# Another order of the work inside a slot, on five engines, and some steps one slot earlier or later

### What does this kernel compute?

```python
# second attention, on y = layernorm(x), context c
Qc, Kc, Vc = y @ Wq_c.T + bq_c, y @ Wk_c.T + bk_c, y @ Wv_c.T + bv_c
Ks, Qs, Vs = c @ Wk_s.T + bk_s, c @ Wq_s.T + bq_s, c @ Wv_s.T + bv_s
char2sub = softmax(Qc @ Ks.T * scale) @ Vs           # 128 x 77 probabilities
sub2char = interp(softmax(Qs @ Kc.T * scale) @ Vc)   # 77 x 128, spread to 128 tokens
gate = sigmoid(concat([char2sub, sub2char]) @ Wg.T + bg)
x = x + gate * char2sub + (1 - gate) * sub2char
# last block, on y = layernorm(x): each of 8 experts takes the 33 best tokens of a sequence
scores = softmax(y @ router_w.T)
gate_vals, sel = top_k(scores.T, 33)
h = gelu(y[sel] @ w1 + b1)
x = x + scatter_add((h @ w2 + b2) * gate_vals, sel)
```

### What does the change do?

Each engine's loop is written as a flat list of steps with their d or k, by a helper `group_at(t, d)`, which gives the group whose d falls into slot t. Steps that were one call are now two (`x_lin`, `x_scores`, `x_probs`, `x_out`, `x_max`, `x_norm`, `x_exp`). No instruction of arithmetic is added or taken away; semaphores stay the same but for one wait more (`x_self` waits for the copy of Vc). What moves:

- PE: `shared` now stands first in a slot; of the attention, Vc goes from d = 6 to 7, s2 from 8 to 9, `x_out` (now `x_cross`, `x_self`) from 14 to 15; the interpolation stands last in slot 12. `gather` goes to k = 3 to 10, after `gated`; `back` to 32 to 39, `place` to 35 to 42.
- ACT: the copy of Qc goes from d = 7 to 6, of Kc to 8, both behind the gelus of the slot; the first `x_exp` from 10 to 9, the second to 11; `cs` from 15 to 14; `ot` one step later, `ys` one earlier; `shared` behind most of the slot.
- DVE: `xe` and `oh` one step later; the first `put` from 40 to 37; `r_exp` from 27 to 26, `r_top` from 29 to 30; the first `x_norm` from 11 to 10; `x_add` and `val` of the context behind `shared`; `tk_copy` from the slot's start to directly before `r_cut`.
- POOL: `og` one step earlier and first in the slot, ahead of `ln_scale`. SP: the store of an even group at 40, of an odd one at 44.

```diff
+def group_at(t, d, parity=None):
+    g, r = divmod(t - d, 12)
+    return [g] if r == 0 and 0 <= g < NG and parity in (None, g % 2) else []
...
@@ act @@
-            def x_exp(g):
+            def x_exp(g, j):
...
-                    if d == 7:
-                        lin(g, "qc", 5, x["QC"], 512, bqc)
-                        lin(g, "kc", 6, x["KC"], 512, bkc)
...
-                    if d == 10:
-                        x_exp(g)
+                for u, k in esteps(t):
+                    if k in range(6, 14):
+                        ot(u, k - 6)
+                    if k in range(13, 29):
+                        he(u, (k - 13) // 2, (k - 13) % 2)
...
+                for g in group_at(t, 6):
+                    lin(g, "qc", 5, DS[g % 2]["QC"], 512, bqc)
...
+                for g in group_at(t, 14):
+                    x_copy(g, "cs", 5, DS[g % 2]["CS"])
+                for g in group_at(t, 8):
+                    lin(g, "kc", 6, DS[g % 2]["KC"], 512, bkc)
...
+                for g in group_at(t, 9):
+                    x_exp(g, 0)
+                for g in group_at(t, 11):
+                    x_exp(g, 1)
@@ pe @@
+                for u, k in esteps(t):
...
+                    if k in range(4, 12):
+                        gated(u, k - 4)
...
+                    if k in range(32, 40):
+                        back(u, k - 32)
+                    if k in range(3, 11):
+                        gather(u, k - 3)
@@ dve @@
-                    if d == 32 and g % 2:
-                        tk_copy(g // 2)
...
+                for g in group_at(t, 20):
+                    x_add(g)
+                for g in group_at(t, -8):
+                    L.wait_ge(p_kqv, context_count(g, 2))
+                    val(7, DS[g % 2]["VS"], C, "bv_s", v_va)
...
+                for g in group_at(t, 32, 1):
+                    tk_copy(g // 2)
...
+                for g in group_at(t, 32, 1):
+                    r_cut(g // 2)
+                for g in group_at(t, 20):
+                    L.wait_ge(*xv(g, "xo"))
+                    ln_stats(LNE, g, grp(XO, g))
...
+                for g in group_at(t, 30, 1):
+                    r_top(g // 2)
```

More of the change, by code:

```diff
@@ L1607, in dve @@
             for t in range(SLOT0, SLOTS + 1):
[L1608 to L1629 removed]
+                for g in group_at(t, 26):
+                    le(g)
@@ L1661, in experts_out @@
+                for g in group_at(t, 1):
+                    L.wait_ge(v_cb, 8 * g + 8)
+                    ln_stats(LNX, g, grp(XO, g))
+                for g in group_at(t, 3):
+                    L.wait_ge(d_sc, 16 * 2 * NB)
+                    ln_apply(LNX, g, grp(XB, g), grp(XO, g))
+                for g in group_at(t, 10):
+                    x_norm(g, 0)
         def experts_out(L, e, k):
```

346 lines of the change are left out of this document (156 added, 190 removed).

### What did one profiled run look like?

One profiled execution on the slowest core, in us unless ns is written; L12 is line 12 of the kernel. 1 busy time (PEld: TensorE's weight loads), 2 busy tenths in 40 slices (PEclk: granted clock), 3 DMA queues, 4 the chain that ended last, 5 costly groups with the idle time before them and its releaser, 6 DMA issues.

```text
span 1102.8 us, 23340 instructions
## 1 busy us (share of the span) xinstructions
PE 978.3 (89%) x8694; PEld 766.7 (70%) x8694; DVE 651.8 (59%) x2135; ACT 585.8 (53%) x1341; POOL 466.7 (42%) x752
## 2 busy tenths in 40 slices
PE   4888898988888789899989999979978998989998
PEld 2556665656566567788878887857766876778877
DVE  4658865767576864756763333657786466455331
ACT  4668887786767677423333332333334653654453
POOL 6236645658585845666620000234455245113010
PEclk8889998897989899999999999988999998998999
DMA  7745442323232202000011332300001332321421
GB/s 182 184 122 152 113 118 69 85 64 84 82 82 77 76 18 83 13 14 6 4 37 53 106 105 56 105 20 20 20 20 18 99 87 25 82 77 38 137 61 55
DMA packets 72944, 78.58 MB, mean 71 GB/s; under 512 B 8469, under 2 KB 64132, under 8 KB 72832
## 3 DMA queue, kind: packets, MB, share of 16 engines
q1 hardware_dynamic: 67104, 69.61, 22.9%
q0 software_dynamic: 4096, 6.84, 2.9%
q10 hardware_dynamic: 1632, 0.64, 0.3%
HBM read 38.25 MB, written 11.68 MB: 45 GB/s over the span
## 4 chain that ended last, share of the span: by engine, by line
PE 55%; DVE 16%; ACT 11%; POOL 8%; issue 5%; DMA 3%; SPq 1%; DVEq 0%; POOLq 0%; ACTq 0%
PE pb L1075 5%; PE pb L1065 4%; PE pb L802 4%; PE pb L902 3%; PE pb L889 3%; PE pb L891 3%; DVE arena L1211 3%; PE pb L759 3%; PE pb L648 3%; PE pb L793 3%; PE pb L794 2%; DVE XB L1173 2%; PE pb L751 2%; DMA arena<-arena 2%; ACT arena L1685 2%
## 5 line engine op out<-in xcount | busy, mean ns | idle before, releaser
L1211 DVE TENSOR_REDUCE arena<-pb 128x4 f32<-128x308 f32 (+1 forms) x256 | 136.2, 575 | 64.5 <-PE pb L615 64.5
L1685 ACT ACTIVATE arena<-pb 77x512 f32<-77x512 f32 (+1 forms) x256 | 138.8, 597 | 54.3 <-PE pb L631 54.1
L2128 POOL DMA_INDIRECT arena<-yd,arena x64 | 63.5, 993 | 140.4 <-issue 140.4
L1740 ACT ACTIVATE arena<-pb 128x256 f32<-128x256 f32 x128 | 48.7, 385 | 131.2 <-PE pb L794 124.1
L1968 POOL TENSOR_SCALAR arena<-arena 128x4 f32<-128x4 f32 x48 | 9.4, 195 | 193.1 <-DVE arena L1166 191.4
L648 PE MATMUL pb<-arena 77*32 77x128 f32 (+1 forms) x2048 | 88.4, 294 | 0.0
L793 PE MATMUL pb<-XLT,arena 128*128 128x256 f32 x256 | 78.7, 389 | 1.2 <-DVE arena L1371 1.1
L794 PE MATMUL pb<-XLT,arena 128*128 128x256 f32 x256 | 77.3, 384 | 0.0
L2047 POOL DMA_INDIRECT xd<-XB,arena x64 | 64.0, 1000 | 29.4 <-issue 18.8
L1906 ACT ACTIVATE arena<-pb,arena 128x264 f32<-128x264 f32 x128 | 54.6, 484 | 40.7 <-PE pb L1065 40.6
L615 PEld LDWEIGHTS pb<-arena 64*128 64x128 bf16 x1024 | 29.4, 100 | 65.3 <-DVE arena L1211 28.7
(11 more groups left out here) (231 smaller groups left out, 2401.1 us busy)
## 6 DMA issues: line engine op xcount, KB each, us to landing
arena<-arena SPq DMA_DIRECT2D x190, 128.0 KB, 2.5
arena<-in_pe SPq DMA_DIRECT2D x32, 514.5 KB, 3.6
arena<-in_pr SPq DMA_DIRECT2D x8, 768.0 KB, 4.9
arena<-arena SPq DMA_DIRECT2D x43, 77.0 KB, 2.2
xd<-arena SPq DMA_DIRECT2D x8, 320.0 KB, 3.2
arena<-xd SPq DMA_DIRECT2D x8, 320.0 KB, 5.5
yd<-arena SPq DMA_DIRECT2D x8, 320.0 KB, 5.1
XO<-in_x SPq DMA_DIRECT2D x8, 256.0 KB, 3.6
```

Source lines behind the costliest of these rows:

```text
L1211: e.tensor_reduce(NM[i % 2][0][:, b, 4 * h:4 * h + 4, h2], bk[B + h2][:, 0:4 * nk].rearrange("p (t k) -> p t k", t=4), AX, ALU.max, negate ...
L1685: e.activation(PT[n % 2][0:nk, 512 * hf:512 * hf + 512], bk[2 + hf][0:nk, :], ACT.Exp, scale=SC8).then_inc(a_exp, 1)
L2128: e.indirect_dma_start(G[x % 8], None, yd, bass.IndirectOffsetOnAxis(ap=IDG.bitcast(U32)[:, k, b:b + 1], axis=0), bounds_check=None, oob_i ...
```

### How fast was the old version?

| | before |
|---|---|
| median of 3 runs (lowest, highest) | 1101.03 us (1100.28, 1107.3) |
| the profiled execution | 1104.57 us, its span 1102.8 us |
| the loop over slots in it | 688 to 1102.8 us |
| of the span: PE, DVE, ACT, POOL busy | 89%, 59%, 53%, 42% |

### What was predicted before the run?

PE was taken as the bound, with about 46 us of idle time and the lower clock's cost to win. Terms summed to -3.9 us, 1104.57 to 1100.7 profiled, so a run median of about 1097, range 1089 to 1106.

### What happened to the run time?

The kernel now needs 0.99% less time.

The changed kernel has a median of 1095.16 us (19 runs, 1087.21 to 1102.32). The kernel before, run beside it, has 1107.18 us (19 runs, 1100.28 to 1113.81); the 1101.03 known ahead was the median of three runs at the low end of that. The ratio is 0.9901, interval 0.9882 to 0.9921: about 11 us faster, give or take 2. The profiled execution took 1093.71 us.

The account below looks back on a forecast made before the run.

Parts of the forecast that it names:

- The start: Slot -8: `val` goes behind two shared-expert steps, shortening PE's 0.95 us wait before the product down; -0.7 us (0 to -0.95).
- Slots 0 to 47: Shared expert: denser PE order, but DVE's unchanged chain to layernorm still releases PE; 0 us (-2 to +1).
- what PE wins before such a point it waits longer at it: Slots 0 to 47: time PE wins ahead of `x_turn` and `te` is waited again there for DVE's layernorm; 0 us.
- Gathers: Gathers of units 0, 1 and 2: of 5.4 us waits at `gather` and `gated`, 2.5 go (0 to 5.4).
- First gelus: Units 0 and 1: PE's 1.89 us wait for the first gelu goes in both; -3.8 us (-3.8 to 0).
- Exponentials among gelus: Groups 4 and 6: two exponential blocks instead of one, with added table loads; +0.9 us (0 to +5.1).
- `te` of groups 4 and 6: Chain to `te` starts 0.95 us later, twice, plus 0.5 at `context_lin`; +2.4 us (+0.5 to +4).
- The rest: Unit 2's `gated`, work ahead of unit 3's `ps`, earlier store and first `put`; -0.2 us together, give or take 0.4.
- The marks: Profile signs: L1065 about 4.5 us, L670 14 to 17, slot 47 near 4, PE idle down some 4, clock near 0.94.
- The faster rival: Over 1% faster: layernorm chains finish earlier, L670's waits and time at 1.2 GHz shrink; near 1083 us; chance 0.17.
- The slower one: Over 1% slower: `context_lin` waits 2.65 us for bank 6 in six places, +16 us, near 1113; chance 0.10.
- The exposed loads: No change: added table loads in groups 4 and 6 are exposed, +5.1 in place of +0.9, 1101 us; chance 0.13.

### Why was the prediction right, and where it was not?

**The time.** 1097 with a range of 1089 to 1106 held 1095.16. But it was made of a gain of 3.9 us and a base of 1101.03, and both were too low: the base by 6 us, the gain by 7. That the two errors nearly cancel, and the median lies 2 us from the forecast, is luck. As a ratio I forecast about 0.996 (1097 over 1101.03), and 0.9901 was measured. The sign was right, the size was off by nearly three.

**The start.** Forecast -0.7. The wait of 0.95 us is 0.36 now: -0.6.

**Slots 0 to 47.** Forecast 0. With filled waits that is what the stage shows (97.94 us at 0.98 before, 98.07 at 1.00 after). Without filling it gained 1.1 to 3.0 us through the clock. The step "what PE wins before such a point it waits longer at it" held: PE's idle time in stage 1 even rose, from 13.4 to 16.0 us (13.0 to 13.5 in the second profiles). What I left out is that the same idle time in other pieces can mean another clock.

**Gathers.** Forecast -2.5 for units 0 to 2, with ends of 0 and -5.4. In the first profiles the waits of the two lines fell by 4.1 us, but units 0 and 1 of the changed kernel ran there at 0.94 and 0.92. At full clock unit 1 won 2.1 us (3.5 to 1.4), and units 2 and 3 won 0.3; unit 0 can't be compared at one clock. So the term was too small, but by how much no run shows, and nothing says that it lay past my end. The step "DVE's copies `xe` are still behind `combine`" held in part: at full clock `gather` still waits 2.0 us for these copies, and POOL's share at `gated` is 0.9. The 0.0 and 0.4 of the first profile belong to stages in which PE ran in part at 1.2 GHz.

**First gelus.** Forecast -3.8, and both waits of 1.89 us are gone. The reason as I gave it, two copies and the product with Wv, was not complete: moving the copies alone took 0.58 us of each, and undoing the gathers gave back 0.42. The share of the product with Wv, 0.89 by subtraction, is argued.

**Exponentials among gelus.** Forecast +0.9, measured nothing to +0.2. The new wait in slot 58 is there with 0.93 us, and the one of 1.01 is gone. What I over-priced is `context_lin`: 0.80 us in place of 0.60, not 0.6 more.

**`te` of groups 4 and 6.** Forecast +2.4. The waits ahead of it were 2.36 and 2.71 us. Now they are 0.97 and 1.63 for group 4 (`x_scores`, `ps`), and 0.98, 1.01 and 0.34 for group 6 (`x_scores`, `place`, `te`): 4.9 in all against 5.1. The step that failed is "A third `back` now stands ahead of `x_back` on PE", with 0.47 us for it in each group. The chain does start later by it, but PE is not idle for it: between `x_back` and `te` one `place` more has moved in (six in place of five), work that stood behind `te` before. I counted a shift as a loss. Of the terms that the rows fix it has the largest error: 2.4 us lost by the forecast, none by the measurement.

**The rest** was -0.2. Stage 4 gives -2.2 at full clock (105.33 with the waits filled before, 103.13 in the run with one block, both at 1.00). Up to 0.9 of it is the `place` that left the stage (six of the 192 products that take 28.3 us). The wait of 0.59 us at unit 3's `ps` is gone, as the `back` and the `place` ahead of it could make it, and 0.3 are the gathers; I had given unit 3 nothing for them. The remainder, 0.4 or more, is not explained.

**Added up.** At about full clock the start, stage 1, stage 3 and stage 4 give -0.6, 0, -3.7 and -2.2. Stage 2 went from 81.71 and 81.48 us (0.96 and 0.97) to 80.63 and 80.66 (0.94 both), so at least -0.8. Together that is some -7.3 us (the `place` that went from stage 4 to stage 2 changes no sum), between the 5 and the 8 that the fitted line leaves at equal clock. The rest of the 11 to 12 us goes with the clock. That the change makes the clock fall less on average is seen in the means of many runs; that it does so by breaking up waits is argued from stage 1, not shown.

**The marks.** I wrote that L670 would still wait 14 to 17 us, that under 10 the chains had got shorter, and that the wait in slot 47 would stay near 4. It is 8.8, and 1.10 in slot 47. The chains did not get shorter. PE, and then DVE, around slot 47 in the changed kernel:

```profile
811.33 1.99 PE L961 MATMUL pb<-arena 128*128 128x77 f32 x16 [0.97 <-DVE arena L1545]
...
819.64 0.24 PE L1043 MATMUL pb<-CST,arena 64*128 64x64 f32 x1 [2.23 <-ACT arena L1883]
820.98 1.12 PE L675 MATMUL pb<-CST,XB 128*128 128x128 f32 x4 [1.10 <-DVE XB L1185]
```

```profile
810.39 0.69 DVE L1517 TENSOR_TENSOR XO<-pb,XO 128x512 f32<-128x512 f32 x1 [0.81 <-PE pb L1018]
811.00 0.27 DVE L1545 COPY arena<-pb 64x128 f32<-64x128 f32 x1
...
819.69 1.23 DVE L1185 TENSOR_SCALAR XB<-XO,arena 128x128 f32<-128x128 f32 x4 [1.13 <-POOL arena L1987]
```

From `x_add` to `te` it takes 10.59 us, where it took 10.26; most of the difference is the copy `tk_copy` (0.27), as foreseen. The wait of 4.28 us is there in three pieces: 0.97 + 2.23 + 1.10 = 4.30. `x_scores` waits for `tk_copy`, which now stands behind `x_add`. `ps` waits for `context_lin`'s copy, because ACT has the first exponentials ahead of it, and they wait for DVE. So a mark on one line was a bad mark: the sum of the lines that wait for one chain would have been a good one (16.8 + 0.6 before, 8.8 + 3.9 + 2.9 + 1.0 = 16.6 after). PE's idle time fell by 6.7 us in place of some 4, and stage 3, at 0.95 before, ran at 0.92. The other marks held: 3.6 us at `e_up` (forecast 4.5), POOL's share at `gated` 0.4 (0.9 at full clock), eight loads for the gelu, two more for the exponentials, and L947 at 3.1 us.

**The rivals.** The faster rival decided by `te` waiting under 2 us, and it does, but through waits that moved. Half of its mechanism, time at the lower clock, is what the timed runs show beyond the waits. What I cited for it, TensorE: Matmul & The Clock Gate of the Trainium skill, Part 1 (idle PE is put to the lower clock, activity releases it), agrees with the filled waits: a mean clock of 0.951 in place of 0.941 before, and 0.959 in place of 0.947 after. The slower one did not happen: `context_lin` waits 3.1 us in all. The exposed loads did not happen either. On the page that I cited for them, ScalarE: Activation LUTs of the Trainium skill, "What ACT_TABLE_LOAD costs", the trace is as before: 1283 ns a load, and no drain in its row.

### What carries over to other kernels?

When steps are reordered on an engine that waits for a chain elsewhere, add up the waits of all lines that hang on that chain before calling it shorter, and before work of the waiting engine that moves ahead of the wait is counted as a loss, look whether other work moves in behind it. Look first at short pairs that alternate between two buffers (here `gather` and `gated`): a product put between two uses of a buffer shortens the wait for the copy that frees it (2.0 to 0.6 us at `gather` in unit 1). And where TensorE is the bound, take the clock out, by comparing stages at the same granted clock or by filling the waits, before a few us are ascribed to an edit: a wait that reads 0.0 in a stretch at 1.2 GHz can come back at 2.4.

### What did the hardware show that was not expected?

The same program with the same waits ahead of it has different clocks in different executions: stage 3 of the kernel before ran at 0.95 and at 0.99, behind 2.36 and 2.35 us. Behind the waits of slots 68 to 71 (0.97 and 1.63 us) stage 3 ran at 0.92 in both profiles of the changed kernel, and at 1.00 in the run with one block of exponentials, which differs in that block alone, and where these waits were 0.97 and 1.64. The stage took 82.00, 82.09 and 77.78 us: 4.3 us for a clock that is 0.08 lower.

What the lower clock costs depends on who is the bound. In stage 3 of the changed kernel, with PE busy for 92% of it at full clock, most is paid: from 0.92 to 1.00 (the run with filled waits, which has none of them in this stage) PE is busy 5.6 us less, and the stage is 4.4 us shorter. The other 1.2 us are waited again, 1.1 of them at `gather` and `gated` (0.3 to 1.4). In stage 1 of the changed kernel 0.98 and 0.94 gave 99.39 and 99.81 us, and in the first block 0.87 and 0.93 gave the same end within 1.3 us.

Products that nobody reads, 48 of them in the kernel before and 54 in the changed one, took 7 us and 5 us off the mean time. They cost nothing where they end before the wait does: 17 of them ahead of `x_turn` (two matmuls of the trace each) took 3.96 us, and PE still waited 0.57.

```profile
723.08 3.96 PE L674 MATMUL pb<-CST 128*128 128x128 f32 x34
727.60 0.66 PE L680 MATMUL pb<-CST,XB 128*128 128x128 f32 x4 [0.57 <-DVE XB L1205]
```
